# Another order of VectorE, ScalarE and GpSimd inside a unit of an eight-expert FFN on one core

## The edit

The number of operations and their sizes stay as they are. On TensorE the three products of a split pair are ordered so that the two with the high weights are adjacent, and the down adapters' products are issued one by one, each behind the waits that it needs, in another order. On ScalarE the adapters' copies are cut in four and spread over the step, and the silus stand ahead of some of them. On VectorE the adapters' low parts are made at the start of the unit's own step, no longer at the end of the step before, the weighted adapters come after the down adapters' sum, the G rows after the tail's product, and mA ahead of the tail's low part. On GpSimd the piece of the next expert's weights stands ahead of the silus' scalings and waits for the adapters' low part. In the functions below `product(..., first, last)` starts and closes a sum in PSUM, and `copy` is a ScalarE activation.

```diff
--- before.py
+++ after.py
@@ -327,7 +327,7 @@
                 return mm
 
             def three(w_hi, w_lo, v_hi, v_lo):
-                return [(w_hi, v_hi), (w_lo, v_hi), (w_hi, v_lo)]
+                return [(w_hi, v_hi), (w_hi, v_lo), (w_lo, v_hi)]
 
             pe.wait_ge(q_in, 16 * 3)
             for m in range(KH):
@@ -466,12 +466,13 @@
                     pe.wait_ge(adw_hi, n.e + 1)
                     pe.wait_ge(adw_lo, n.e + 1)
                 pe.wait_ge(hiA[n.p], n.now)
-                pe.wait_ge(loA[n.p], n.now)
+                pe.wait_ge(ad_sum[1 - n.p], n.last)
+                product(pad, [(ADt[:, n.w, 0, :], Ahi[n.p])], last=False)
                 pe.wait_ge(thiC[n.p], n.now)
                 pe.wait_ge(tloC[n.p], n.now)
-                pe.wait_ge(ad_sum[1 - n.p], n.last)
-                product(pad, [(ADt[0:CW, n.w, 1, :], tail2[0:CW, :]),
-                              (ADt[:, n.w, 0, :], Ahi[n.p]), (ADt[:, n.w, 0, :], Alo[n.p])]).then_inc(ad_mm[n.p], 1)
+                product(pad, [(ADt[0:CW, n.w, 1, :], tail2[0:CW, :])], first=False, last=False)
+                pe.wait_ge(loA[n.p], n.now)
+                product(pad, [(ADt[:, n.w, 0, :], Alo[n.p])], first=False).then_inc(ad_mm[n.p], 1)
 
             def gate_up(n, fresh, starting=False):
                 packed = slice(0, KR + 3 * K)
@@ -670,55 +671,63 @@
             chunks(act, phase1)
             routed_rows(NCH - 1)
 
-            def adapters_high(n):
-
-                g, u = slice(0, KR), slice(KR, P)
+            def gate_high(n):
                 act.wait_ge(ap_ok[n.p], n.now)
                 act.wait_ge(gB_mm[n.p], n.same)
-                copy(Vg[n.p][g, :], ap[g, :]).then_inc(vg_hi[n.p], 1)
-                copy(Vu[n.p][u, :], ap[u, :]).then_inc(vu_hi[n.p], 1)
-
-            def adapters_high_again(n):
-
-                g, u = slice(0, KR), slice(KR, P)
-                copy(Xg[n.p][g, :], ap[g, :]).then_inc(xg_hi[n.p], 1)
-                copy(Xu[n.p][u, :], ap[u, :]).then_inc(xu_hi[n.p], 1)
+                copy(Vg[n.p][0:KR, :], ap[0:KR, :]).then_inc(vg_hi[n.p], 1)
+
+            def up_high(n):
+                copy(Vu[n.p][KR:P, :], ap[KR:P, :]).then_inc(vu_hi[n.p], 1)
+
+            def gate_high_again(n):
+                copy(Xg[n.p][0:KR, :], ap[0:KR, :]).then_inc(xg_hi[n.p], 1)
+
+            def up_high_again(n):
+                copy(Xu[n.p][KR:P, :], ap[KR:P, :]).then_inc(xu_hi[n.p], 1)
 
             def tail_silu(n):
                 act.wait_ge(gC_mm[n.p], n.now)
                 act.wait_ge(mulC[1 - n.p], n.last)
                 act.activation(sC[TAILS, :], pC[0:TAIL, :], ACT.Silu).then_inc(silC[n.p], 1)
 
+            def main_silu(n):
+                act.wait_ge(gA_mm[n.p], n.now)
+                act.wait_ge(mulA[1 - n.p], n.last)
+                act.activation(sA, pA, ACT.Silu).then_inc(silA[n.p], 1)
+
             for prev, cur, nxt, (t, _j), more in steps(act):
                 if prev is None:
                     act.wait_ge(sg_mm, 3 * NCH)
-                    adapters_high(cur)
+                    gate_high(cur)
+                    up_high(cur)
                     groups_exp(NCH - 1)
-                    adapters_high_again(cur)
+                    gate_high_again(cur)
+                    up_high_again(cur)
                     load_silu()
                     act.wait_ge(zeros_ok, 5)
                     tail_silu(cur)
                     group_rows(NCH - 1)
                     group_rows_high(NCH - 1)
-                    adapters_high(nxt)
+                    main_silu(cur)
+                    gate_high(nxt)
                     act.wait_ge(soft_out, 64 * NCH)
                 else:
                     act.wait_ge(ad_mm[prev.p], prev.now)
                     act.wait_ge(ad_sum[1 - prev.p], prev.last)
                     copy(adx[KR:P, :], pad[KR:P, :]).then_inc(ad_cp[prev.p], 1)
+                    with when(act, t, (16,), more):
+                        tail_silu(cur)
                     with when(act, t, (15, 16), more):
-                        adapters_high(nxt)
+                        gate_high(nxt)
                     act.wait_ge(adp_ok[prev.p], prev.now)
                     act.wait_ge(y_mm[prev.p], prev.same)
                     copy(Rhi[prev.p][0:KR, :], adx[0:KR, :]).then_inc(ad_hi[prev.p], 1)
                     with when(act, t, (16,), more):
-                        tail_silu(cur)
+                        main_silu(cur)
                 with when(act, t, (15, 16), more):
-                    adapters_high_again(nxt)
+                    up_high(nxt)
+                    gate_high_again(nxt)
                 with when(act, t, (16,), more):
-                    act.wait_ge(gA_mm[cur.p], cur.now)
-                    act.wait_ge(mulA[1 - cur.p], cur.last)
-                    act.activation(sA, pA, ACT.Silu).then_inc(silA[cur.p], 1)
                     act.wait_ge(mulC[cur.p], cur.now)
                     act.wait_ge(y_mm[cur.p], cur.same)
                     copy(Rhi[cur.p][TAILS, :], mC[TAILS, :]).then_inc(hiC[cur.p], 1)
@@ -728,6 +737,8 @@
                     copy(Ahi[cur.p], mA).then_inc(hiA[cur.p], 1)
                     act.wait_ge(loC[cur.p], cur.now)
                     copy(tail2[TAILS, :], f32(Rlo[cur.p][TAILS, :])).then_inc(tloC[cur.p], 1)
+                with when(act, t, (15, 16), more):
+                    up_high_again(nxt)
                 if prev is None:
                     g_high(1)
                 if t in (8, 16):
@@ -941,27 +952,24 @@
                     adapters_low(cur)
                     groups_normalised(NCH - 1)
                     shared_add(NCH - 1)
-                with when(dve, t, (15, 16), more):
+                if prev is None:
                     adapters_weighted(nxt)
-                if prev is not None:
+                else:
+                    with when(dve, t, (16,), more):
+                        adapters_low(cur)
                     n = prev
                     dve.wait_ge(ad_cp[n.p], n.now)
                     dve.wait_ge(ad_hi[1 - n.p], n.last)
                     dve.wait_ge(ad_lo[1 - n.p], n.last)
                     dve.tensor_tensor(adx[0:KR, :], pad[0:KR, :], adx[KR:P, :], ALU.add).then_inc(ad_sum[n.p], 1)
+                    with when(dve, t, (15, 16), more):
+                        adapters_weighted(nxt)
                     dve.wait_ge(ad_sum[n.p], n.now)
                     dve.wait_ge(wdn_in[n.p], n.same * 16 + 16)
                     dve.tensor_tensor(adx[0:KR, :], adx[0:KR, :], wdn[n.p][0:KR, :], ALU.mult).then_inc(adp_ok[n.p], 1)
                     dve.wait_ge(ad_hi[n.p], n.now)
                     dve.tensor_tensor(Rlo[n.p][0:KR, :], adx[0:KR, :], f32(Rhi[n.p][0:KR, :]), sub
                                       ).then_inc(ad_lo[n.p], 1)
-                with when(dve, t, (15, 16), more):
-                    adapters_low(nxt)
-                if t == 7:
-                    g_gate_up(cur.e + 1, 1)
-                if t == 15:
-                    with dve.If(more):
-                        g_gate_up(cur.e + 1, 0)
                 if prev is None:
                     dve.wait_ge(zeros_ok, 5)
                 with when(dve, t, (16,), more):
@@ -971,15 +979,20 @@
                     dve.wait_ge(thiC[1 - n.p], n.last)
                     dve.wait_ge(loC[1 - n.p], n.last)
                     dve.tensor_tensor(mC[TAILS, :], pC[TAILS, :], sC[TAILS, :], ALU.mult).then_inc(mulC[n.p], 1)
-                    dve.wait_ge(hiC[n.p], n.now)
-                    dve.wait_ge(y_mm[n.p], n.same)
-                    dve.tensor_tensor(Rlo[n.p][TAILS, :], mC[TAILS, :], f32(Rhi[n.p][TAILS, :]), sub
-                                      ).then_inc(loC[n.p], 1)
+                    if t == 7:
+                        g_gate_up(n.e + 1, 1)
+                    if t == 15:
+                        with dve.If(more):
+                            g_gate_up(n.e + 1, 0)
                     dve.wait_ge(scA[n.p], n.now)
                     dve.wait_ge(gB_mm[n.p], n.now)
                     dve.wait_ge(hiA[1 - n.p], n.last)
                     dve.wait_ge(loA[1 - n.p], n.last)
                     dve.tensor_tensor(mA, pB, sA, ALU.mult).then_inc(mulA[n.p], 1)
+                    dve.wait_ge(hiC[n.p], n.now)
+                    dve.wait_ge(y_mm[n.p], n.same)
+                    dve.tensor_tensor(Rlo[n.p][TAILS, :], mC[TAILS, :], f32(Rhi[n.p][TAILS, :]), sub
+                                      ).then_inc(loC[n.p], 1)
                     dve.wait_ge(hiA[n.p], n.now)
                     dve.tensor_tensor(Alo[n.p], mA, f32(Ahi[n.p]), sub).then_inc(loA[n.p], 1)
                 if prev is not None:
@@ -1091,6 +1104,10 @@
             pool.memset(sC, 0.0).then_inc(zeros_ok, 1)
             pool.wait_ge(zeros_ok, 5)
             for prev, cur, nxt, (t, j), more in steps(pool):
+                if j is not None:
+                    with when(pool, t, (9, 10), more):
```

(5 more changed lines are left out.)

## The computation

```python
def _fused_linear(x, W, qa, qb, scale, w):
    out = x @ W.T
    a = jnp.einsum('th,krh->tkr', x, qa)
    b = jnp.einsum('tkr,khr->tkh', a, qb)
    mix = jnp.einsum('tkh,tk->th', b, w)
    return out + scale[None, :] * mix

def expert(muW, gW, gqa, gqb, gs, uW, uqa, uqb, us, dW, dqa, dqb, ds, w):
    xe = x + w @ muW.T
    gate = jax.nn.silu(_fused_linear(xe, gW, gqa, gqb, gs, w))
    up = _fused_linear(xe, uW, uqa, uqb, us, w)
    return _fused_linear(gate * up, dW, dqa, dqb, ds, w)

outs = jax.vmap(expert, ...)(...)
y = jnp.einsum('fth,tf->th', outs, scalar)
sh = silu(hidden @ sh_gate_W.T) * (hidden @ sh_up_W.T) @ sh_down_W.T
return y + sh        # the kernel returns x + this
```

## The kernel as it stood

| | |
|---|---|
| median of 3 executions | 951.16 us (951.14 to 951.94) |
| the profiled execution | 951.66 us, its span 949.4 us |
| granted TensorE clock, mean | 0.988 of full speed |
| PE busy | 892.0 us (94%), 3748 products |
| PEld (weight loads) busy | 685.3 us |
| DVE (VectorE) busy | 736.8 us (78%) |
| ACT (ScalarE) busy | 591.7 us (62%) |
| POOL (GpSimd) busy | 390.7 us (41%) |
| the chain that ended last, by engine | PE 58%, issue 12%, DVE 12%, ACT 8%, POOL 6% |

### Profiler output for the unedited kernel

The page is one execution under the profiler, slowest core; times in us unless marked ns, Lnnn a source line. Parts: engine busy times, 40 slices in busy tenths (PEclk is TensorE's granted clock), DMA queues, the critical chain, the costliest instruction groups (busy, mean ns, idle before and its releaser), DMA issues.

```text
span 949.4 us, 15097 instructions
## 1 busy us (share of the span) xinstructions
PE 892.0 (94%) x3748; PEld 685.3 (72%) x3748; DVE 736.8 (78%) x1026; ACT 591.7 (62%) x940; POOL 390.7 (41%) x325
## 2 busy tenths in 40 slices
PE   4898899879999999999999999999999999999996
PEld 3776666657777777777777777777777777777774
DVE  6699987567777777777777777787788778778784
ACT  3666665656666666666666666666666666666663
POOL 4676675333334333433343434443344344433221
PEclk9999999989999999999999999999999999999998
DMA  6300111532233223322332232223222322222233
GB/s 214 105 23 23 29 38 25 164 80 68 68 112 93 68 68 112 92 68 68 110 92 68 71 107 92 68 73 108 90 72 69 115 83 71 74 61 71 77 100 132
DMA packets 39791, 78.77 MB, mean 83 GB/s; under 512 B 4640, under 2 KB 6048, under 8 KB 39776
## 3 DMA queue, kind: packets, MB, share of 16 engines
q1 hardware_dynamic: 39200, 78.43, 27.7%
q10 hardware_dynamic: 576, 0.17, 0.1%
HBM read 70.06 MB, written 8.52 MB: 83 GB/s over the span
## 4 chain that ended last, share of the span: by engine, by line
PE 58%; issue 12%; DVE 12%; ACT 8%; POOL 6%; DMA 1%; DVEq 1%; SPq 1%; POOLq 0%; ACTq 0%
PE ps L326 58%; ACT arena_r L546 4%; DVE arena_f L954 2%; DVE arena_f L951 2%; ACT arena_f L546 1%; POOL arena_r L1057 1%; DVE arena_f L982 1%; POOL arena_f L1097 1%; POOL arena_r L1062 1%; DVE arena_f L973 1%; DVE arena_r L984 1%; DVE arena_r L924 1%; ACT L607 1%; ACT arena_f L581 1%; DVE arena_f L796 1%
## 5 line engine op out<-in xcount | busy, mean ns | idle before, releaser
L546 ACT ACTIVATE arena_r<-arena_f 64x512 fp32r<-64x512 f32 (+4 forms) x490 | 310.4, 636 | 192.2 <-DVE arena_f L973 97.7
L326 PE MATMUL ps<-h_split,arena_r 128*128 (+3 forms) x1056 | 275.3, 400 | 4.5 <-DVE h_split L789 2.8
L1097 POOL TENSOR_TENSOR arena_f<-arena_f 128x512 f32<-128x512 f32 x64 | 82.8, 1293 | 410.8 <-ACT arena_f L690 410.8
L326 PE MATMUL ps<-arena_r 128*128 128x512 f32 (+3 forms) x880 | 229.8, 399 | 9.8 <-ACT arena_r L546 5.2
L326 PEld LDWEIGHTS ps<-h_split,arena_r 128*128 128x128 f32 (+1 forms) x1056 | 196.0, 188 | 57.5 <-issue 7.6
L326 PE MATMUL ps<-h_split,W_even 128*128 (+3 forms) x768 | 203.1, 400 | 1.2 <-POOL W_even L1035 1.0
L326 PEld LDWEIGHTS ps<-arena_r 128*128 128x128 f32 (+3 forms) x880 | 163.1, 188 | 53.0 <-issue 7.7
L326 PEld LDWEIGHTS ps<-h_split,W_even 128*128 128x128 f32 (+1 forms) x768 | 142.5, 186 | 40.9 <-issue 4.5
L326 PE MATMUL ps<-arena_r,W_even 128*128 128x512 f32 (+4 forms) x640 | 166.3, 397 | 0.0
L326 PEld LDWEIGHTS ps<-arena_r,W_even 128*128 128x128 f32 (+4 forms) x640 | 119.2, 186 | 31.0
L1101 POOL TENSOR_TENSOR arena_f<-arena_f 128x512 f32<-128x512 f32 x64 | 112.4, 1755 | 44.6 <-ACT arena_f L721 44.6
(11 more groups left out here) (99 smaller groups left out, 848.2 us busy)
## 6 DMA issues: line engine op xcount, KB each, us to landing
arena_f<-soft_scratch SPq DMA_DIRECT2D x128, 256.0 KB, 3.4
arena_r<-packed_scratch SPq DMA_DIRECT2D x192, 48.0 KB
arena_f<-soft_scratch SPq DMA_DIRECT2D x64, 128.0 KB
raw<-in_raw SPq DMA_DIRECT2D x8, 996.0 KB, 5.0
y<-in_xT SPq DMA_DIRECT2D x8, 512.0 KB, 4.0
out_T<-y SPq DMA_DIRECT2D x8, 512.0 KB, 3.5
packed_scratch<-arena_r SPq DMA_DIRECT2D x24, 128.0 KB
scales<-in_scale SPq DMA_DIRECT2D x8, 368.0 KB, 4.3
```

Source lines behind the costliest of these rows:

```text
L326: mm = pe.matmul(out, lhsT, rhs, start=first and n == 0, stop=last and n == len(parts) - 1)
L546: return act.activation(out, in_, ACT.Copy)
L1097: pool.tensor_tensor(sC, sC, scl[cur.p], ALU.mult).then_inc(scC[cur.p], 1)
```

## Timing with the edit

New time over old: 0.9705, so faster.

The kernel after takes 924.25 us (median, 922.34 to 925.0), the kernel before 951.55 us in the same comparison: the ratio is 0.9705, 95% interval 0.9686 to 0.9723, so 27.3 us less. The profiled execution took 923.62 us.

A forecast was written before the change was run, and what follows sets the result against it. The prediction took TensorE to bound the kernel. Of 34.8 us of pauses ahead of the down adapters 3 us stay, so 32 us go and 5 us come back: 951 - 32 + 5 = 924 us, range 917 to 939 us.

The forecast's parts named there:

- TensorE bounds it: From about 199 to 938 us, TensorE's products follow one another almost without pause, except ahead of the down adapters' first load.
- The 34.8 us of pauses: TensorE's idle time ahead of the down adapters' first load: 41 pauses of 18.1 us and 9 longer of 16.7 us.
- mA ahead of the tail's low part, about 0.96 us earlier: On VectorE, making mA before the tail's low part was to bring it about 0.96 us earlier.
- The main silu comes about 0.6 us earlier: On ScalarE, the main silu no longer stands behind the two X copies, estimated to give another 0.6 us.
- Starting the first adapter product without the low part gives 0.5 us of further room: On TensorE, the first down adapter product need not await A's low part: about 0.5 us of further room.
- The nine long pauses close too: TensorE's nine pauses of 1.86 us, attributed to units with G rows on VectorE, were expected mostly to close.
- The order of the high-weight products saves nothing: On TensorE, reordering the high-weight products was to save nothing, as the number of loads and products is the same.
- I take off 5 us for pauses that come back elsewhere: An allowance of 5 us against the gain, for units in which a pause comes back elsewhere.
- The way to the slower side: Adapters' low parts delay C's closing loads 0.8 us in each of 64 units: costs 51 us, 970 us; slower 0.05.

## Looking back

### Why the prediction of 924 us held, and which of its steps did not

**The main cause.** The kernel before was not bound by TensorE. In an ordinary unit (four of each eight; the other four lie around the work for the next expert) a closed circle through VectorE, ScalarE and GpSimd took 11.37 us in the mean (11.3 and 11.4 us in turn), while TensorE's own work takes 11.19 us with the old order of its products and 11.13 us with the new one. Leaving out 30 us of TensorE's products in the kernel before moved the time from 951.5 to 949.4 us only; the same cut in the kernel after took it from 924.3 to 906.1 us. The change made the circle shorter than TensorE's work, and most of it by one swap: with VectorE's product mA (gate times up) put ahead of the tail's low part and nothing else, the kernel took 933.9 us, 18 of the 27 us. This is the circle in one unit of the kernel before, in the timeline (start, length, engine, operation):

```profile
512.86 1.78 POOL L1101 TENSOR_TENSOR arena_f<-arena_f 128x512 f32<-128x512 f32 x1 [0.65 <-ACT arena_f L721]
...
514.90 0.69 DVE L976 TENSOR_TENSOR arena_r<-arena_f,arena_r 48x512 fp32r<-48x512 f32 x1 [0.69 <-ACT arena_r L546]
...
515.62 0.69 DVE L982 TENSOR_TENSOR arena_f<-ps,arena_f 128x512 f32<-128x512 f32 x1
...
516.35 0.63 ACT L546 ACTIVATE arena_r<-arena_f 128x512 fp32r<-128x512 f32 x1 [0.82 <-DVE arena_f L982]
...
517.01 0.69 DVE L984 TENSOR_TENSOR arena_r<-arena_f,arena_r 128x512 fp32r<-128x512 f32 x1 [0.70 <-ACT arena_r L546]
...
517.62 1.22 DVE L932 TENSOR_TENSOR y<-y,ps 128x1024 f32 x1
517.85 0.19 PEld L326 LDWEIGHTS ps<-tail_hi_lo,down_adapter 112*128 112x128 f32 x1 [0.40 <-issue]
...
518.75 0.68 DVE L918 TENSOR_TENSOR arena_f<-ps,arena_f 128x512 f32<-128x512 f32 x1
518.86 0.60 ACT L546 ACTIVATE arena_f<-ps 64x512 f32<-64x512 f32 x1 [1.22 <-PE ps L326]
...
519.48 1.28 ACT L546 ACTIVATE arena_r<-arena_f 64x512 fp32r<-64x512 f32 x2
...
520.92 0.63 ACT L546 ACTIVATE arena_r<-arena_f 64x512 fp32r<-64x512 f32 x1 [0.16 <-DVE arena_f L954]
521.58 0.59 ACT L690 ACTIVATE arena_f<-ps 48x512 f32<-48x512 f32 x1
...
522.20 1.29 ACT L546 ACTIVATE arena_r<-arena_f 64x512 fp32r<-64x512 f32 x2
...
523.51 0.60 ACT L721 ACTIVATE arena_f<-ps 128x512 f32<-128x512 f32 x1
...
524.18 1.77 POOL L1101 TENSOR_TENSOR arena_f<-arena_f 128x512 f32<-128x512 f32 x1 [0.65 <-ACT arena_f L721]
```

Read it from scaling to scaling, 512.86 to 524.18 us: scaling, the tail's low part, mA, A's high part, A's low part, then the down adapters and the copy of their sum (or, beside them, the addition to y and the weighted adapters), the adapters' two high copies, the adapter row's high part, the tail's silu, two more copies, the main silu, scaling. Of TensorE's work only the three down adapters are on it. The large pause of TensorE ahead of them, the only thing I looked at, is TensorE's slack against this circle.

Where VectorE also makes the G rows, coefficient rows for the next expert, the circle is longer still. In the kernel before they stood ahead of the tail's product (L973; three operations, 559.74 to 560.68 us in the unit below), so ScalarE waited 2.43 us for that product and not 1.46 us, and the unit took 12.76 us. In the kernel after, where the tail's product goes first, that unit takes 11.14 us:

```profile
561.44 0.63 ACT L546 ACTIVATE arena_r<-arena_f 48x512 fp32r<-48x512 f32 x1 [2.43 <-DVE arena_f L973]
...
565.04 0.19 PEld L326 LDWEIGHTS ps<-tail_hi_lo,down_adapter 112*128 112x128 f32 x1 [1.60 <-ACT arena_r L546]
...
565.15 0.42 PEld L326 LDWEIGHTS ps<-arena_r,down_adapter 128*128 128x128 f32 x2
```

By the distances between the loads, about 19 us of the 27 us come from the four units of each eight that lie around this one, and about 8 us from the ordinary ones. The swap gave part of both: 11 us of the former and 7 us of the latter.

**"TensorE bounds it."** This step was wrong, as above. The time came out because the pauses of the engine that waits show, a little too large, how far the circle is longer than its own work; closing them all is worth about that much, whichever of the two is called the bound. The 34.8 us of pauses fell to 1.7 us. That the sum came out within a microsecond is luck in part, as the terms below show.

**"mA ahead of the tail's low part, about 0.96 us earlier."** Right. mA starts 0.03 us behind the end of the scaling, where it was 0.99 us (503.16 to 504.15 us). Alone the swap took off 18 us.

**"The main silu comes about 0.6 us earlier."** Right in size. From the start of B's products to that of the main silu it was 0.75 us before (511.43 to 512.18) and is 0.20 us after (500.27 to 500.47). Not foreseen: GpSimd's scaling behind it fell from 1.78 to 1.30 us, since VectorE's adapter low part no longer runs into it.

**"Starting the first adapter product without the low part gives 0.5 us of further room."** It gave no room where room was needed. With only the down adapters' products issued one by one in the kernel before, the time was 948.0 instead of 951.9 us. In the circle above, the copy of the adapters' sum ends at 519.46 us and the weighted adapters at 519.43 us: two branches of equal length meet there, and to shorten the one through TensorE brings almost nothing. In the kernel after TensorE arrives 1.23 us after A's low part is done, so the split waits have nothing to bridge there.

**"The nine long pauses close too."** Right of the kernel after, where 3 pauses are left in all. But their mean of 1.86 us describes none of them, and not all nine are units in which VectorE makes G rows: seven are, with 1.60 to 1.64 us each, one of 4.41 us stands ahead of the first unit, and one of 1.03 us ahead of the last. With the swap alone 12 pauses of 12.0 us in all stayed, so those need the rest of the change. Of the last 9.7 us between 933.9 and 924.3 us, about 6 us lie in the units around the G rows and about 3 us in the pair order, by the distances between the loads; with the swap alone an ordinary unit already took 11.18 us in the mean, TensorE's own work in the old order. Which part of the rest of the change did the former was not tried: the places of the G rows, of the adapters' low parts, of ScalarE's copies and of GpSimd's piece were never changed alone.

**"The order of the high-weight products saves nothing."** This missed by a little: with the old pair order put back the kernel took 927.1 us, 2.9 us more (two comparisons against the kernel before, whose intervals overlap a little), and an ordinary unit 11.19 instead of 11.13 us.

**"I take off 5 us for pauses that come back elsewhere."** The size fits, the kind does not. The pauses ahead of the down adapters fell by 33.1 us, and all idle time of the weight loads by 31.6 us (span less busy time: 949.4 - 685.3 = 264.1 us and 921.8 - 689.3 = 232.5 us), so only 1.5 us came back elsewhere. But a pause of the weight loads costs less than its length. Behind a pause the second load starts 0.10 or 0.11 us after the first, in 49 of the 50 places (565.04 and 565.15 us above), and without one 0.22 or 0.23 us. So about 0.12 us of each pause was made up at once, some 6 us in all by this estimate. The same overlap explains most of why the loads' busy time rose by 4.0 us, from 685.3 to 689.3 us, at the same 3748 loads. The pause ahead of the first unit was worth almost nothing: it fell from 4.41 to 1.42 us, but TensorE reached that place 2.75 us later (197.54 instead of 194.79 us). These two took away about 9 us, and the new pair order gave back 3 us; none of the three stands in the prediction, and together, by this estimate, they make about 6 us, close to its 5 us.

**The way to the slower side.** I named the adapters' low parts at the start of the unit, behind the addition to y, as what could hold up the closing products of C. It is real, and it is the next bound. With the tail's low part again ahead of mA and the old waits, the pause stood there (0.43 us in one unit), an ordinary unit took 11.4 us, and the kernel 939.1 us. In the kernel after the load has 0.16 us to spare, and with 30 us of TensorE's products left out of it the unit fell by 0.28 us only, from 11.13 to 10.85 us. Without the swap and the split waits, the rest of the change is worth 13 us and not the 24 to 27 us that I had expected of it. The loss that the prediction named here, 0.8 us in each unit and 970 us, did not come.

### What to carry to other kernels

A pause of the busiest engine says roughly how much can be won, not what sets the pace. Taking work out of that engine shows it: if the time stays, another path sets it. Follow the chain backwards from the pause for a whole unit, until the same operation comes again: if it closes without that engine, shorten that circle, and look for a second branch of equal length before taking a wait away. An order that serves one wait can move the pause to the next one, so after a reorder look for how far each wait of the busiest engine is from being the last.

### What the runs showed of the hardware

VectorE's low part of the adapters took 1.78 us in the kernel before, where it started 0.06 us behind GpSimd's scaling of 1.29 us, and 0.69 us in the kernel after, where GpSimd is idle then. The scaling, with that low part 0.06 us behind it at 510.98 us:

```profile
510.92 1.29 POOL L1097 TENSOR_TENSOR arena_f<-arena_f 128x512 f32<-128x512 f32 x1 [6.04 <-ACT arena_f L690]
```

In the other direction, GpSimd's scaling took 1.78 us when it started 0.07 us behind such an operation of VectorE, and 1.30 us beside one that reads PSUM. VectorE's busy time fell by 50 us at the same count of instructions: 68 us in this low part alone (111.5 to 43.9 us), of which 13 us came back in the adapter row's product, which now meets GpSimd's piece (43.7 to 57.0 us). GpSimd's fell by 36 us, 29 us of it in the scaling of the main silu (112.4 to 83.0 us). The Trainium skill, "SBUF — State Buffer", section "SBUF: two separate sides", says that a VectorE operation with two SBUF inputs and a GpSimd operation that reads SBUF lock each other out for the whole instruction, and whichever starts first has the port. The trace agrees nearly: 1.29 - 0.06 us of waiting and about 0.69 us of own work would make 1.92 us, and 1.78 us was measured. The tail's low part with the swap alone is alike: 0.75 us until GpSimd's end at 510.01 us and 0.69 us would make 1.44 us, and 1.29 us was measured. Here the second operation was done 0.14 or 0.15 us sooner than by the recorded end of the first; why was not tried.

A weight load behind a pause of 0.3 us or more is followed closer by the next one, after 0.10 or 0.11 us instead of 0.22 or 0.23 us, so such a pause costs about 0.12 us less than its length.

Two products with the same weights one behind the other still have two loads each, but ran a trace faster: 2140 instead of 2131 products in 500 us, both with PE never idle at a granted clock of 1.00. The cause of this 0.4% was not looked for.
